# Moving the preceding expert's results behind the first third of the last two expert steps, and the last step's subtractions to VectorE

## What was changed

The number of looped steps goes from six turns to five, so that the last three steps (experts 13, 14, 15) are written out. In the steps of experts 14 and 15, `back`, `stage` and `give` of the preceding expert stand after the first third or, on ScalarE in expert 14's step, after the next expert's weight split. In expert 15's step VectorE does the three subtractions of `rest`, counted by a semaphore of their own, `hl_last`.

```diff
-        R0, LOOPS = 3, (E - 4) // 2
+        R0, LOOPS, SOON = 3, (E - 6) // 2, 2
+        LAST = R0 + 2
...
-            list(step(expert(LOOPS, R0 - 1), expert(LOOPS, R0), None, True))
+            for r in range(R0, LAST + 1):
+                list(step(expert(LOOPS, r - 1), expert(LOOPS, r), expert(LOOPS, r + 1) if r < LAST else None, r > LAST - SOON))
...  TensorE, back
-                        pe.wait_ge(hl_ready, 3 * u.q + k + 1)
+                        if ending:
+                            pe.wait_ge(hl_last, k + 1)
+                        else:
+                            pe.wait_ge(hl_ready, 3 * u.q + k + 1)
...  ScalarE, step
                 high(u, 0)
-                if soon:
-                    if not after:
-                        split2(u)
+                if soon and not after:
+                    split2(u)
                     for j in range(2):
                         stage(before, j)
...
                 high(u, 1)
                 if after and new_set(u, after):
                     split13(after)
+                if soon and after:
+                    for j in range(2):
+                        stage(before, j)
...  VectorE
+            def rest(u, m):
+                n = rows_of[m]
+                dve.wait_ge(hh_high, 3 * u.q + m + 1)
+                nc.vector.tensor_tensor(hs[u.p][1][0:n, m, :], sg[0:n, m, :], hs[u.p][0][0:n, m, :].bitcast(F32),
+                                        ALU.subtract).then_inc(hl_last, 1)
...  VectorE, step: rest(u, 0) after split2(u), rest(u, 1) after gated(u, 1), rest(u, 2) after gated(u, 2)
+                if not after:
+                    rest(u, 0)
...  GpSimd, step
-            def step(before, u, after, soon=False):
+            def step(before, u, after):
                 k = u.q - B
+                soon, last = k >= E - SOON, k == E - 1
                 for s in range(SLOTS):
-                    if s in (2, 4, 6):
+                    if s in (2, 4, 6) and not last:
                         rest(u, s // 2 - 1)
-                    if s == 2 and soon:
+                    if s == 4 and soon:
                         give(k - 1, 0)
                         give(k - 1, 1)
-                    if s == 0 and k >= 2:
+                    if s == 0 and 2 <= k <= E - SOON:
                         give(k - 2, 1)
```

More of the change, by code:

```diff
@@ L1182, in mixture_stage @@
         xT_out = [a.sem(f"xT_out{k}") for k in range(4)]
-        out_done, dense_out = a.sem("out_done"), a.sem("dense_out")
-        R0, LOOPS = 3, (E - 4) // 2
+        out_done, dense_out, hl_last = a.sem("out_done"), a.sem("dense_out"), a.sem("hl_last")
+        R0, LOOPS, SOON = 3, (E - 6) // 2, 2
+        LAST = R0 + 2
         rows_of = [P] * (FC - 1) + [FLAST]
@@ L1322, in hidden, with back @@
                     last.then_inc(h_done, 1)
-            def back(u, j):
+            def back(u, j, ending=False):
                 w, h = w2[u.slot], hs[u.p]
@@ L1413, in tensor @@
             for j in range(2):
-                back(expert(LOOPS, R0), j)
+                back(expert(LOOPS, LAST), j, True)
         def scalar(act):
@@ L1551, in scalar @@
             for j in range(2):
-                stage(expert(LOOPS, R0), j)
+                stage(expert(LOOPS, LAST), j)
         def vector(dve):
@@ L1616, in step @@
                     split_x(after, 1)
+                else:
+                    rest(u, 1)
                 yield
@@ L1621, in step @@
                 gated(u, 2)
+                if not after:
+                    rest(u, 2)
                 yield
@@ L1907, in gpsimd @@
             for k in range(E):
-                list(step(expert(0, k - 1) if k > 0 else None, expert(0, k), expert(0, k + 1) if k + 1 < E else None,
-                          k == E - 1))
+                list(step(expert(0, k - 1) if k > 0 else None, expert(0, k), expert(0, k + 1) if k + 1 < E else None))
             for j in range(2):
```

## The program it belongs to

```python
g = einsum('ecd,eid->eci', buf, W1)      # buf: up to 256 gathered rows for each expert, D = 512, I = 352
u = einsum('ecd,eid->eci', buf, W3)
h = silu(g) * u
out = einsum('eci,edi->ecd', h, W2)
y_pairs = out[e, posc] * (w.reshape(-1) * valid)[:, None]
y = y_pairs.reshape(T, K, D).sum(axis=1)
```

## Baseline

| | before |
|---|---|
| median of 3 runs | 768.2 us |
| lowest, highest | 764.73, 770.99 us |
| span of the profiled execution | 765.4 us |
| TensorE busy | 688.8 us, 90% |
| VectorE busy | 509.7 us, 67% |
| ScalarE busy | 408.6 us, 53% |
| GpSimd busy | 391.6 us, 51% |
| mean granted TensorE clock | 0.978 |

### Profiler output for the unedited kernel

The page is one execution under the profiler, slowest core; times in us unless marked ns, Lnnn a source line. Parts: engine busy times, 40 slices in busy tenths (PEclk is TensorE's granted clock), DMA queues, the critical chain, the costliest instruction groups (busy, mean ns, idle before and its releaser), DMA issues.

```text
span 765.4 us, 19439 instructions
## 1 busy us (share of the span) xinstructions
PE 688.8 (90%) x7407; PEld 601.5 (79%) x7408; DVE 509.7 (67%) x1010; ACT 408.6 (53%) x848; POOL 391.6 (51%) x592
## 2 busy tenths in 40 slices
PE   0777798899899987999999999999999999999994
PEld 0554577777677766888899988999999999999992
DVE  4759578988877889764378894434666767667640
ACT  0677466676566765544453232223666566665651
POOL 2410487888888875321123352133257667576643
PEclk9999799999999999999999999999999999999996
DMA  7885555456545512777522313315588879888844
GB/s 249 285 278 192 143 176 159 134 154 197 159 140 175 174 68 111 276 274 257 192 75 91 109 56 110 97 57 177 185 240 225 243 236 232 249 228 249 235 95 55
DMA packets 90217, 134.62 MB, mean 176 GB/s; under 512 B 16704, under 2 KB 43840, under 8 KB 90144
## 3 DMA queue, kind: packets, MB, share of 16 engines
q1 hardware_dynamic: 73472, 106.04, 42.4%
q0 software_dynamic: 7168, 17.04, 11.2%
q10 hardware_dynamic: 9504, 10.55, 4.3%
HBM read 92.06 MB, written 33.95 MB: 165 GB/s over the span
## 4 chain that ended last, share of the span: by engine, by line
PE 70%; DVE 8%; ACT 4%; issue 3%; POOL 3%; DMA 1%; POOLq 0%; ACTq 0%; DVEq 0%
PE psH L1319 32%; PE psY L1339 16%; PE psQ L731 4%; PE ring L748 4%; PE psO L776 3%; PE ring L716 2%; PE ring L742 2%; ACT dec L820 2%; DVE dec L901 2%; PE psT L1299 2%; PE psR L1366 2%; ACT sq L844 1%; PE psT L1374 1%; POOL out L1842 1%; DMA out<-ystage,sidx 1%
## 5 line engine op out<-in xcount | busy, mean ns | idle before, releaser
L1319 PE MATMUL psH<-xh,w13h 128*128 128x256 f32 (+1 forms) x768 | 220.7, 287 | 0.8 <-issue 0.8
L1319 PE MATMUL psH<-xh,w13l 128*128 128x256 f32 (+1 forms) x768 | 215.4, 280 | 0.0
L1319 PE MATMUL psH<-xl,w13h 128*128 128x256 f32 (+1 forms) x768 | 215.1, 280 | 0.0
L1810 POOL TENSOR_TENSOR hl<-sg,hh 128x256 fp32r<-128x256 f32 (+1 forms) x96 | 78.7, 832 | 179.7 <-ACT hh L1442 179.2
L1319 PEld LDWEIGHTS psH<-xh,w13h 128*128 128x128 f32 (+1 forms) x768 | 138.0, 180 | 9.2 <-issue 8.3
L1319 PEld LDWEIGHTS psH<-xl,w13h 128*128 128x128 f32 (+1 forms) x768 | 138.3, 180 | 0.8
L1319 PEld LDWEIGHTS psH<-xh,w13l 128*128 128x128 f32 (+1 forms) x768 | 138.0, 180 | 0.0
L1573 DVE TENSOR_TENSOR sg<-sg,psH 128x256 f32<-128x256 f32 (+1 forms) x96 | 40.0, 416 | 97.9 <-ACT sg L1437 97.9
L1437 ACT ACTIVATE sg<-psH 128x256 f32<-128x256 f32 (+1 forms) x96 | 36.4, 379 | 128.6 <-PE psH L1319 127.9
L901 DVE SCALAR_TENSOR_TENSOR dec<-psQ,dec 128x512 f32<-128x512 f32 x128 | 79.4, 681 | 36.2 <-PE psQ L731 36.2
L820 ACT ACTIVATE dec<-ring 128x512 f32<-128x512 f32 x128 | 71.2, 596 | 19.3 <-PE ring L719 18.7
(11 more groups left out here) (229 smaller groups left out, 1398.5 us busy)
## 6 DMA issues: line engine op xcount, KB each, us to landing
raw<-w13T SPq DMA_DIRECT2D x64, 352.0 KB, 4.5
gcT<-ctxT ACTq DMA_DIRECT2D x8, 1024.0 KB, 6.0
kT<-ctxT SPq DMA_DIRECT2D x16, 512.0 KB, 4.4
ctxs<-ctx SPq DMA_DIRECT2D x16, 512.0 KB, 3.8
xn<-xnorm SPq DMA_DIRECT2D x16, 512.0 KB, 4.0
out<-xres SPq DMA_DIRECT2D x16, 512.0 KB, 4.9
raw<-w2T SPq DMA_DIRECT2D x16, 512.0 KB, 4.1
qst<-qT_all SPq DMA_DIRECT2D x14, 512.0 KB, 5.2
```

Of the source, the lines that this page charges most:

```text
L1319: last = nc.tensor.matmul(psH[m][0:n, v, :], w[wp][:, c, col:col + n], x[xp][:, c, :], start=(c == 0 and k == 0), stop=(c == DC - 1 and k ...
L1810: nc.gpsimd.tensor_tensor(hs[u.p][1][0:n, m, :], sg[0:n, m, :], hs[u.p][0][0:n, m, :].bitcast(F32), ALU.subtract).then_inc(hl_ready, 1)
```

## Expected

The prediction took TensorE to bound the expert steps and a chain of scatters to set the end; the last scatter going 1.8 us later gave 768.2 + 1.8 = 770.0 us, range 763.5 to 776.5.

## On the chip

The edit hardly moved the run time (+0.38%).

The changed kernel takes 770.59 us (median of 17 runs, 767.42 to 772.74), the kernel before 767.74 us (median of 17, 764.73 to 770.99). The ratio is 1.0038, 95% interval 1.0023 to 1.0053: slower by 2.9 us.

What follows compares the result with a forecast made beforehand.

Steps and rivals of the forecast that it cites:

- The sign and the way: Whole kernel: slower, 768.2 to 770.0 us, through later splits, load and scatters; within 1% 0.76, slower by over 1% 0.19.
- The split of expert 15's weights moves by about 4 us and TensorE stalls for 2.2 us: Expert 14's step: ScalarE's split moves from 727.87 to about 731.9, VectorE's end to about 736.0; TensorE wants weights at 733.8.
- Expert 13's scatters stay near where they were: Expert 14's step: scaling expert 13's results stands behind the same weight split, so their scatters hardly move.
- Expert 14's scatters come 2 us later: Last step: second weights split about 4 us later delays expert 15's load, which ScalarE awaits before scaling; scatters 2 us later.
- The last scatter follows expert 14's by one landing: Kernel end: the last scatter, tied to expert 14's by one landing, goes about 1.8 us after its present 757.62.
- The subtractions on VectorE take away 2.47 us of stall and 3.1 us of slow matmuls: Last step: TensorE's wait for GpSimd's low part and its slow matmuls go, but the scatters would have to come earlier too.
- The danger that the clock falls after the new stall: After TensorE's new stall: two or more thirds at about half speed, end near 778 us; no chance of its own given.

Runs made afterwards that it cites:

- six turns: Whole change with its order of work, but the loop makes six turns and only two steps are written out; 771.01 us against 767.76 before, ratio 1.0048.

## Afterwards

### Why the prediction was right

**The main cause.** In expert 14's step, expert 13's results were made ahead of the second third. That pushed the two weight splits behind it (expert 15's first weights, expert 14's second) back by 4.3 and 4.5 us, and with them the load of expert 15's second weights. ScalarE waits for this load before it scales expert 14's results, so expert 14's scatter came later, and the kernel ends a nearly fixed time behind that scatter (17.8 to 18.3 us in seven of nine traces). The moved results alone took 770.21 us against 766.98 (ratio 1.0042, 1.0026 to 1.0057), VectorE's subtractions alone 766.88 against 766.98 (1.0006, 0.9986 to 1.0026). With the whole change but both splits put forward the loss was gone: 1.0004 (0.9988 to 1.002).

**The forecast** was 768.2 + 1.8 = 770.0 us; measured were 770.59 against 767.74, so +2.9 us. The sign and the way were right; the sum was 1.1 us short. Step by step, with the tail as the time from the start of expert 14's hidden layer (720.41 us before, 724.27 after) to the end:

- *The split of expert 15's weights moves by about 4 us and TensorE stalls for 2.2 us.* It started 7.46 us into the tail before (727.87 - 720.41) and 11.73 after (736.00 - 724.27), 4.3 us later; the stall was 2.40 us. (727.87 + 4.18 is 732.05 and not 731.9; the 0.15 us change nothing.)
- *Expert 13's scatters stay near where they were.* The first started 0.7 us later in the tail.
- *Expert 14's scatters come 2 us later, behind a load that waits for a split 4 us later.* The way was right, and this is the term that was too small: 3.4 us later than in the one trace of before (25.07 to 28.45), and 4.5 us later than in a trace with the order of before and three steps written out (23.95). The load was issued 4.5 us later in the tail, but it also took longer, for which the forecast had no term: 6.15 us for its second part, issued behind expert 13's scatters, where it was at most 4.2 us before, issued just ahead of them (735.64 us, the first scatter at 735.78). Which part of the delay binds was not told apart by times: scaling expert 14's results ahead of that load brought the scatter 2.0 us forward in the trace, up to the landing of expert 13's, and the kernel still took 769.73 us against 766.98.
- *The last scatter follows expert 14's by one landing, so it goes 1.8 us later.* After, it did, and the end came 17.9 us behind expert 14's first scatter. In the trace before it did not: TensorE at the low clock set the end, 19.9 us behind that scatter. So of the 3.4 us only 1.3 show between these two tails. The forecast made the scatter's delay too small and gave back nothing for the slow matmuls at the end; the two errors work against each other, and that the sum came so near is in part luck.
- *The subtractions on VectorE take away 2.47 us of stall and 3.1 us of slow matmuls, which needs earlier scatters to count.* The stall fell to 0.43 us, and the subtractions alone brought nothing measurable. The 3.1 us were no steady cost: with the order of before and three steps written out TensorE stalled for 1.36 us and went on at the full granted clock.
- *The danger that the clock falls after the new stall* did not come true in the trace after: granted clock 1.00 in the 9.6 us behind it.

**What stays open.** In the trace of before the tail was 45.0 us, in a trace with the same order and three steps written out 41.7; the ratio of their times is 0.9987, with an interval that holds 1. How often the long tail comes in unprofiled runs isn't known. So the 2.9 us can't be split exactly: the traces of before and after differ by 1.3 us in the tail, those at the full clock (order of before written out, and after) by 4.6 us. Nor were the early splits tried in the order of before: that they undo the loss, and do not make up for it with a gain of their own, is read from the one trace, where expert 14's scatter comes 21.2 us into the tail and TensorE's own work sets the end.

### What to carry to other kernels

Where every engine goes through a fixed list, moving a block of work forward on one engine delays, on all of them, what stands behind the next block. Look for what in these lists feeds a later stage, here two weight splits and a load, and let it go first into the idle time that the move opens (ScalarE stood idle for 6.26 us). Here that took the loss back, but gained nothing over the kernel before (ratio 1.0004). Where the end hangs on a chain of transfers, count the time from the start of the last transfers that must follow one another, and expect little from taking away a stall elsewhere (here 766.88 us against 766.98). And one trace's tail is one draw: TensorE's stall was on the chain in the trace of before, and off it in the trace with the same order and three steps written out. So compare tails from a fixed mark, with a second trace of the same order.

### What the runs showed of the hardware

**TensorE's clock after a gap.** Windows of the kernel before, of the one after, and of the one with expert 15's first weights split early (us, busy times and counts by engine, granted clock, DMA share, GB/s):
```profile
749.80:756.40 6.60, 6.60 (x15) 4.80 (x15) 0.00 (x0) 0.69 (x1) 2.38 (x3) 0.52 0.27 38
```
```profile
740.40:750.00 9.60, 8.97 (x55) 7.75 (x56) 4.34 (x6) 3.75 (x6) 4.99 (x4) 1.00 0.66 130
```
```profile
743.50:749.50 6.00, 5.96 (x20) 4.80 (x21) 0.34 (x2) 1.42 (x3) 0.00 (x0) 0.72 0.55 146
749.50:755.00 5.50, 5.50 (x49) 5.50 (x49) 3.01 (x5) 2.53 (x6) 3.80 (x4) 1.00 0.25 28
```
In each of the three TensorE had been busy throughout the stretch ahead of the gap, at a granted clock of 1.00 (740.0 to 747.3, 732.0 to 737.9 and 735.0 to 741.4 us). After 2.47 us of standing still the granted clock was 0.52, near the lower level (1.2 GHz), to the end of TensorE's work; after 2.40 us it stayed at 1.00 (2.4 GHz); after 2.09 us it was 0.72 in the mean of 6 us and 1.00 again behind them. The length of the gap alone did not tell which.

**A scatter's issue beside VectorE.** In the kernel after, VectorE:
```profile
742.12 1.23 DVE L1592 TENSOR_TENSOR w2l<-raw,w2h 128x1024 fp32r<-128x1024 f32 x1 [1.44 <-ACT w2h L1459]
743.26 0.68 DVE L1595 TENSOR_TENSOR w2l<-raw,w2h 96x512 fp32r<-96x512 f32 x1
743.87 1.72 DVE L1616 COPY wsel<-xrows 128x2 f32<-128x2 f32 x1
```
GpSimd's issue at 742.27 us took 2.50 us beside them, where 1.55 is usual, and the copy took 1.72 us where 0.17 is usual. The same issue took 2.50 us in all four traces with the splits late and expert 13's results moved (after, six turns, the moved results alone, the scaling first). In the order of before these subtractions end ahead of the issue, and it took 1.55 us. The Trainium skill (SBUF — State Buffer, Who interferes with whom) says that a VectorE instruction with two inputs in SBUF contends with a GpSimd instruction that reads SBUF, the one holding the shared ports while the other waits; the longer issue agrees with it. The copy has one input, so that sentence does not speak of it, and why it took longer stays open. No run here moved the subtractions alone, so the cause of the longer issue is not shown either.

**A scatter's landing**, where it is on a chain of waits, took from 4.92 us behind the start of its issue (three steps written out, expert 14's second scatter) to 7.63 us (expert 14's scaling first, expert 13's second, whose issue was the one of 2.50 us), for the same 128 rows of 512 values.
